# Attention row scaling moved from ScalarE to VectorE, and a semaphore of its own for the second weight cast

### What is the reference?

```python
xn = _layernorm(x)                                  # x: (4, 4096, 1024)
x = x + _L0_attn_ref(xn, ...) + _L0_ffn_ref(xn, ...)

# attention: 16 heads of 64 + 32 rotary features, causal
scores = einsum('bhqd,bhkd->bhqk', q, k) * scale    # -inf above the diagonal
m = max(scores)
exp_scores = exp(scores - m)
attn = exp_scores / (sum(exp_scores) + C)           # C = exp(lobo_log)
y = einsum('bhqk,bhkd->bhqd', attn, v) @ Wo

# feed-forward: x @ w1 (1024 x 4096), rounded to 1/256, piecewise-linear
# GELU, rounded, @ w2 (4096 x 1024), rounded
```

### Which lines change?

The scaling of a row by the reciprocal, an activation on ScalarE issued after the exponentials of both rows, becomes a `tensor_scalar` on VectorE behind the reciprocal of the same row. The transpose of a row is issued within the loop over the two rows and waits for that row's scaling. Apart from this, the eight casts of the second weight count on a semaphore of their own, which the loads of that weight wait for; the loads of the first weight wait for the first eight casts alone.

```diff
+    s_wf2 = sem("wf2", dma=True)
...
-    s_fr = sem("fr")
...
             ev("gpsimd", (lambda e, i=i: e.dma_start(
                 out=w2bf[i * 512:(i + 1) * 512, :],
-                in_=w2d[i * 512:(i + 1) * 512, :])), incs=[(s_wf, 16)])
+                in_=w2d[i * 512:(i + 1) * 512, :])), incs=[(s_wf2, 16)])
...
-        ev("sync", f, waits=[s_wf, (s_w2l, s_w2l.n)] +
+        ev("sync", f, waits=[s_wf2, (s_w2l, s_w2l.n)] +
...
-                    return e.reciprocal(u_t[:, r8 + 9:r8 + 10],
-                                        u_t[:, r8 + 8:r8 + 9])
+                    vhz(e, e.reciprocal(u_t[:, r8 + 9:r8 + 10],
+                                        u_t[:, r8 + 8:r8 + 9]))
+                    return e.tensor_scalar(EB[:, slotE, 0:km],
+                                           EB[:, slotE, 0:km],
+                                           u_t[:, r8 + 9:r8 + 10], None,
+                                           ALU.mult)
                 ev("vector", fred, waits=[s_sex, s_gmx] +
                    ([s_dbg] if (h == 0 and pr == 0 and d_e2 is not None)
-                    else []), incs=[(s_fr, 1)])
-                rowq.append((slotE, km, ub, s_fr.n))
+                    else []), incs=[(s_red, 1)])
                 if rr == 0:
                     ev("vector", (lambda e, kmA=KMU[oiA], kmB=KMU[oiB], k=k:
                                   e.memset(EB[:, (2 * k) % 3, kmA:kmB], 0.0)),
                        waits=([etr_pr[k - 2]] if k >= 2 else []),
                        incs=[(s_red, 1)])
-
-            red_rr = []
-            for slotE_, km_, ub_, frn_ in rowq:
-                ev("scalar", (lambda e, slotE=slotE_, km=km_, ub=ub_:
-                              e.activation(EB[:, slotE, 0:km],
-                                           EB[:, slotE, 0:km], AF.Identity,
-                                           scale=u_t[:, ub + 9:ub + 10])),
-                   waits=[(s_fr, frn_)], incs=[(s_red, 1)])
-                red_rr.append(s_red.n)
-            rowq.clear()
-            Kb = KMU[oiB] // 128
-            pto = 0 if k % 2 == 0 else 28
-            sp = s_etp[k % 2]
-            for rr in range(2):
+                Kb = KMU[oiB] // 128
+                pto = 0 if k % 2 == 0 else 28
+                sp = s_etp[k % 2]
                 ev("sync", (lambda e, rr=rr, K=Kb, k=k, pto=pto: e.dma_start(
                     out=PT[:, pto:pto + K, rr * 128:rr * 128 + 128],
                     in_=EB[:, (2 * k + rr) % 3, 0:K * 128]
                     .rearrange("p (k c) -> p k c", c=128),
                     transpose=True)),
-                   waits=[(s_red, red_rr[rr]), (sp, sp.n)] +
+                   waits=[s_red, (sp, sp.n)] +
                    ([(s_pv, pv_pr[k - 2])] if k >= 2 else []),
                    incs=[(sp, 16)])
```

More of the change, by code:

```diff
@@ L773, in build_program @@
     ev("sync", lambda e: e.nop(), waits=[s_w1l, s_w2l])
-    ev("gpsimd", lambda e: e.nop(), waits=[s_oadd, s_dbg, s_wf])
+    ev("gpsimd", lambda e: e.nop(), waits=[s_oadd, s_dbg, s_wf, s_wf2])
     bld.barrier(s_bar)
@@ L795, in build_program @@
     pend_pv = [None]
-    rowq = []
     smm_hd, vtr_hd, pv_hd = {}, {}, {}
@@ L928, in build_program, with fred @@
                        waits=[s_sex], incs=[(s_dbg, 16)])
-                def fred(e, km=km, ng=len(grps), h=h, ub=ub):
+                def fred(e, slotE=slotE, km=km, ng=len(grps), h=h, ub=ub):
                     r8 = ub
```

### What did one profiled run look like?

The page is one execution under the profiler, slowest core; times in us unless marked ns, Lnnn a source line. Parts: engine busy times, 40 slices in busy tenths (PEclk is TensorE's granted clock), DMA queues, the critical chain, the costliest instruction groups (busy, mean ns, idle before and its releaser), DMA issues.

```text
span 5194.8 us, 37109 instructions; the slowest of 8 cores (5171.3 to 5194.8 us)
## 1 busy us (share of the span) xinstructions
PE 2083.6 (40%) x7072; PEld 834.6 (16%) x7072; DVE 2266.9 (44%) x4198; ACT 1655.4 (32%) x2213; POOL 388.4 (7%) x352
## 2 busy tenths in 40 slices
PE   1111044045444444444544444444444444444445
PEld 0000011011111111111112122122222212221222
DVE  1222230077767667667333334433343344333331
ACT  1111011011111111111035555555555555555540
POOL 1000000022222222222000000000000000000001
PEclk8555568566677777677556666666666666666668
DMA  5222314822222332332323333333333343333344
GB/s 97 55 61 71 94 40 47 99 53 53 67 70 67 75 70 71 71 71 69 77 55 67 69 67 71 67 65 65 65 66 70 67 77 62 63 65 67 66 80 65
DMA packets 883113, 352.69 MB, mean 68 GB/s; under 512 B 831824, under 2 KB 834384, under 8 KB 882384
## 3 DMA queue, kind: packets, MB, share of 16 engines
q1 hardware_dynamic: 871184, 309.89, 28.1%
q0 software_dynamic: 11712, 40.44, 6.1%
HBM read 174.68 MB, written 41.94 MB: 42 GB/s over the span
## 4 chain that ended last, share of the span: by engine, by line
DMA 37%; PE 16%; DVE 16%; issue 12%; ACT 11%; another core or an unknown queue 3%; SPq 2%; DVEq 1%; ACTq 0%; POOL 0%; POOLq 0%
DMA PT<-Ebuf 16%; PE ps L660 7%; DMA W1C<-w1bf 7%; DMA W2C<-w2bf 6%; DVE u_t L919 5%; ACT Ebuf L963 5%; PE ps L632 3%; ACT Ebuf L906 2%; DMA xtile<-xb 2%; PE ps L1008 2%; DVE ps L894 2%; PE ps L811 2%; DMA out<-OB 1%; PE ps L497 1%
## 5 line engine op out<-in xcount | busy, mean ns | idle before, releaser
L919 DVE TENSOR_REDUCE u_t<-Ebuf 128x1 f32<-128x1536 bf16 (+3 forms) x480 | 646.7, 1358 | 792.6 <-ACT Ebuf L906 792.6
L876 PE MATMUL ps<-kasm,qh 96*128 96x512 bf16 (+1 forms) x1152 | 471.1, 528 | 855.8 <-ACT Ebuf L906 832.0
L906 ACT ACTIVATE Ebuf<-ps 128x1536 bf16<-128x1536 f32 (+3 forms) x480 | 543.9, 1135 | 716.1 <-DVE ps L894 588.2
L660 PE MATMUL ps<-xnTq,W1C 128*128 128x512 bf16 x1024 | 433.5, 599 | 822.1 <-DMA W1C<-w1bf 822.1
L1008 PE MATMUL ps<-PT,vtok 128*64 128x256 bf16 x2304 | 464.4, 388 | 440.8 <-DMA PT<-Ebuf 437.3
L963 ACT ACTIVATE Ebuf<-Ebuf,u_t 128x256 bf16<-128x256 bf16 (+15 forms) x256 | 534.6, 2101 | 102.3 <-DVE u_t L948 102.3
L676 ACT ACTIVATE FT<-ps,b1t 128x512 f32<-128x512 f32 x128 | 88.0, 687 | 1268.7 <-PE ps L660 1261.4
L1008 PEld LDWEIGHTS ps<-PT,vtok 128*64 128x64 bf16 x2304 | 356.6, 160 | 589.9 <-issue 528.2
L632 PE MATMUL ps<-W2C,HQ 128*128 128x512 bf16 x1024 | 350.5, 495 | 172.9 <-DVE FT L608 86.8
L894 DVE TENSOR_TENSOR ps<-ps,m12sb 128x128 f32<-128x128 f32 x512 | 124.3, 289 | 490.2 <-PE ps L876 490.2
L660 PEld LDWEIGHTS ps<-xnTq,W1C 128*128 128x128 bf16 x1024 | 128.7, 134 | 1095.6 <-issue 1088.3
(11 more groups left out here) (93 smaller groups left out, 2184.4 us busy)
## 6 DMA issues: line engine op xcount, KB each, us to landing
W2C<-w2bf SPq DMA_DIRECT2D x256, 256.0 KB, 2.7
W1C<-w1bf SPq DMA_DIRECT2D x128, 256.0 KB, 3.4
xtile<-xb SPq DMA_DIRECT2D x32, 512.0 KB, 4.2
xtile<-xq SPq DMA_DIRECT2D x16, 512.0 KB, 3.8
out<-xtile SPq DMA_DIRECT2D x16, 512.0 KB, 3.1
w1bf<-w POOLq DMA_DIRECT2D x8, 1024.0 KB, 48.1
w2bf<-w POOLq DMA_DIRECT2D x8, 1024.0 KB, 121.1
out<-FT POOLq DMA_DIRECT2D x16, 512.0 KB, 5.7
```

The lines of the kernel that those rows point to most:

```text
L660: ins = e.matmul(bkh, W1C[:, fc % 2, dc, :], XNQ[:, dc, tg * 512:(tg + 1) * 512], start=(dc == 0), stop=(dc == 7))
L876: ins = e.matmul(PS[:, (tb + m) * 512:(tb + m) * 512 + wd], QH[0:96, hp, oi * 128:(oi + 1) * 128], KA[0:96, hp, gs + m * 512:gs + m * 512 ...
L906: return e.activation(EB[:, slotE, gs:gs + gl], PS[:, tb * 512:tb * 512 + gl], AF.Exp, scale=SCALE96, accum_out=u_t[:, ub + gi:ub + gi + 1])
L919: ub=ub, gi=gi: e.reduce_max(u_t[:, ub + 3 + gi:ub + 4 + gi], EB[:, slotE, gs:gs + gl], axis=AX.X)),
```

### How long did it take before?

| what | value |
|---|---|
| median of 3 runs | 5206.35 us (5196.58 to 5210.48) |
| profiled execution | 5196.73 us; span of its slowest core 5194.8 us |
| busy over the span | VectorE 44%, TensorE 40%, ScalarE 32%, GpSimd 7% |
| chain that ended last | DMA 37%, TensorE 16%, VectorE 16%, ScalarE 11% |
| transposes into `PT`, issue to landing | 2.4 / 4.9 / 6.9 us (least, median, most) |
| casts, issue to landing, longest | first weight 80.0 us, second 151.9 us |

### What happened to the run time?

Change in run time: -7.1%.

| what | before | after |
|---|---|---|
| median, 8 runs each | 5198.14 us | 4830.8 us (4822.37 to 4839.77) |
| ratio, 95% interval | 1 | 0.9291 (0.9279 to 0.9304) |
| span of the slowest core, profiled execution | 5194.8 us | 4827.9 us |
| attention, median of the 8 cores | 2404 us | 2037 us |
| first first-layer product behind the first cast, median of the cores | 160.6 us | 155.6 us |

"Attention" is taken from the first key projection of the stage to the last value product. It lost 367 us, as much as the difference of the two medians (5198.14 - 4830.8 = 367.3).

A forecast was written before the change was run, and what follows sets the result against it. The prediction took attention, about 2390 us, to be a serial chain per pair of query rows. From 5206 us it subtracted 340 for attention and 22 for the semaphore, giving about 4844 us, range 4750 to 4960.

The forecast's parts named there:

- The sum for attention: Attention, 16 heads: 15 us per head from the first seven pairs and 6 from the tail, about 340 us gained.
- the first seven pairs: Attention, each head's pairs of query rows before the last: their shorter loops together gain 15 us per head.
- the tail: Attention, end of each head, where the last pair's value product waits: gains 6 us per head, less waiting.
- The pair loop: Attention, late pair of query rows: remaining loop with one transpose takes about 16.7 us instead of 21.2.
- the two shortest pairs: Attention, short pairs of query rows: they become VectorE's and gain 0.5 to 3 us each.
- The size of the new scaling: Attention, VectorE scaling of a mean 2176-element row: about 0.7 us at the copy's rate, 0.85 allowed, against 2.1 on ScalarE.
- The strongest way to slower: Attention, VectorE scaling at the reduction's 1.14 ns per element: 420 us given back, about 5265 us; chance 4 in 100.
- The step that failed: Feed-forward start: separate semaphores let first-layer products run under the second casts, winning some 22 us, once.

### Why was the prediction right?

It forecast 4844 us (4750 to 4960), and 4830.8 us was measured, 7.1% less than before. The mechanism and the size of the main term were right; one small term was wrong. That the total came within 13 us is in part luck: attention gave 27 us more than forecast and the semaphore 13 to 22 us less.

**The main cause.** The first row's transpose now runs while the second row is still being worked on, so that only one transpose instead of two stands in line between a pair's scaling and the next pair's second row, whose exponentials wait for both. Shown: the changed kernel with only the issue of both transposes moved behind the pair took 5323 us, 2.7% more than the kernel before, though the scaling stayed short, on VectorE and in its new place. In a late pair the chain of waits there has two transposes of 6.2 us after the last scaling, as the kernel before has two after its first, and the changed kernel has one. Over the whole program transposes were 16% of the chain that ended last before (about 830 us), 10% in the changed kernel (about 480) and 22% with both issued late (about 1170). The two run one after the other because the second waits in the program for the first; whether issuing both at once would do as well, no run tells.

**It takes place and engine together.** Attention took 2404 us before. With the scaling on VectorE, but behind both rows as before, it took 2506 us; with the scaling on ScalarE, but right behind its row so that the transpose could go early, 2586 us; with both changes 2037 us; with both, but the transposes issued late, 2543 us. Each half alone loses 100 to 180 us, and the two together win 367. On ScalarE the early place makes the engine stand still for 602 us before its scalings; on VectorE the old place puts the first row's scaling behind the second row's maximum and leaves both transposes in line.

**The sum for attention: 340 us forecast, 367 measured.** The forecast had 15 us a head from the first seven pairs and 6 from the tail. One late head of each kernel, in the profiled executions, shows 15.7 us and 7.1 us. The pair loop was right in its terms: 7 us for exponentials, maxima and mask, 2 for the last maximum and small operations, 1.1 for the scaling and 6 for one transpose. These add up to 16.1, not to the 16.7 that the prediction states. In the last full pair step, between the first exponentials of two second rows, the kernel after took 16.19 us: 6.7, 1.9, 1.15 and 6.4 for the transpose with its issue (two neighbouring heads: 17.43 and 15.93). The same step took 22.04 us before. (Counted between first exponentials of first rows, which do not wait for that transpose, it is 18.35 against 21.2.) The gain was spread less evenly than forecast: counted between first rows, the two shortest pairs, forecast to gain at least 0.5 us, grew (6.29 to 7.00 us and 8.87 to 9.47 us), which fits the scaling's new place on VectorE, in front of the second row's mask; three middle pairs gave 4 us each (17.40 to 13.09 and 18.66 to 14.53 are two of them).

**The size of the new scaling.** A VectorE scaling was taken at 0.85 us a row, from the rate of a bf16 copy; it measured 0.79 us. By the Trainium skill, "VectorE: DVE Perf Modes", section "Mode 4×_2P — both tricks at once", an operation with one bf16 source and a constant can deliver four results a cycle when both sides lie in SBUF. The trace fits this: 0.26 ns per element between 1536 and 4096 elements, a quarter of the 1.04 ns per element of VectorE's bf16 maxima beside it (420 ns for 256 elements, 1486 for 1280); how many results a cycle that is, the trace does not say.

**The strongest way to slower** was a scaling at the rate of the maximum, 1.65 us a row more, 420 us in all. The condition did not occur, but the price was sound: a second pass over each row, 215 us of VectorE's time with the idle time before it, added 206 us to attention.

**The step that failed: 22 us from the separate semaphore.** The prediction let the first products run under the second weight's casts. The semaphore did release the loads some 75 us earlier, but they landed only as the casts ran out, 75 us after their issue (a median load takes 3.4 us in the changed kernel). Alone, the semaphore gave 0 to 9 us (ratio 0.9991, 0.9982 to 1.0000). That the casts held the loads up is shown: with the second casts held back until the first two pieces had landed, these took 3.2 to 3.7 us, the first product ran 82 us behind the first cast instead of 155, and the third piece, issued beside the casts, kept the next product waiting for 76 us. In the changed kernel's 954 to 1029 us the cast queue moved 7.86 MB in 368 packets, 92.3% of the 16 engines' time, and the load queue 0.52 MB in 2071 packets. By the Trainium skill, "DMA: Bandwidth & Descriptors", section "Queues, rings and completion order", an engine takes turns between its queues by whole packets. A load of 1024 packets has 64 on each of the 16 engines, and the casts some 23 large ones there in that time, so that by this rule, if its packets are those that the profile counts, an estimate is that a load keeps meeting casts until these run out. The landing time fits; no run here tells this from another way of sharing.

### What carries over to other kernels?

When an operation moves to another engine, ask first which transfer its result releases and what that transfer can then run under: here the freed 535 us of ScalarE were worth nothing by themselves, and the order of the transposes was worth some 500 us of attention (2543 against 2037). Check whether the engine that is relieved was hiding a wait, and whether the receiving engine's queue lets the operation run early without holding up its next work. A wait that is split does not help while what comes after it shares a saturated resource with the other half. And time a loop where its chain passes: between the exponentials that wait for the transposes the late pair fell by 5.9 us, between the pairs' first exponentials only by 2.9.

### What was not expected of the hardware?

A 256 KB load of many small packets, issued beside casts that kept the 16 DMA engines over 90% busy, took about 75 us to land, against 3.2 to 3.7 us with the casts held back. In the kernel with the scaling left behind both rows, a scaling that was 2.7 times shorter (0.78 against 2.1 us a row) on an engine with idle time made the program 2% slower.
